# The mixture's routing in the rounds instead of the entrance, and round 1's query stacks from another queue

**Trace summary.** How to read it: one execution, slowest core, us unless ns; L and a number is a source line. 1 busy time by engine, 2 the same in 40 slices (tenths; PEclk the granted TensorE clock), 3 DMA queues, 4 the chain that set the end, 5 groups by cost and what they waited for, 6 DMA issues and landing times.

```text
span 955.6 us, 12667 instructions
## 1 busy us (share of the span) xinstructions
PE 912.9 (96%) x4129; PEld 540.0 (57%) x4129; DVE 630.0 (66%) x1277; ACT 414.6 (43%) x789; POOL 104.7 (11%) x108
## 2 busy tenths in 40 slices
PE   8898899999999999999899999999999998999988
PEld 4747455546757545544876645554676754555445
DVE  6757898864735598883662689886473558888231
ACT  3011276772311357676221237677231135767420
POOL 5321000000321000000420100000032100000000
PEclk9999999999999999999999999999999999999999
DMA  8201698502200488812020168850220047870020
GB/s 256 62 1 23 99 111 104 90 2 88 89 1 1 94 103 116 100 35 90 7 85 1 45 96 113 104 90 3 88 89 0 1 95 99 120 89 2 2 88 22
DMA packets 45472, 64.62 MB, mean 68 GB/s; under 512 B 9910, under 2 KB 33884, under 8 KB 45148
## 3 DMA queue, kind: packets, MB, share of 16 engines
q1 hardware_dynamic: 43800, 63.22, 37.5%
q10 hardware_dynamic: 1412, 0.53, 0.2%
q0 software_dynamic: 192, 0.01, 0.0%
HBM read 25.40 MB, written 2.10 MB: 29 GB/s over the span
## 4 chain that ended last, share of the span: by engine, by line
PE 78%; DVE 10%; issue 4%; ACT 3%; SPq 2%; DMA 1%; POOL 0%; DVEq 0%; ACTq 0%
PE PS L1106 33%; PE PS L1340 12%; PE PS L1300 12%; PE PS L1316 11%; DVE neg_max L980 4%; PE PS L1416 3%; SPq L443 2%; PE PS L1397 1%; DMA KS<-k_parts 1%; PE PS L1154 1%; PE PS L1193 1%; PE PS L1196 1%; PE PS L1194 1%; DVE stats L800 1%; PE PS L1405 1%
## 5 line engine op out<-in xcount | busy, mean ns | idle before, releaser
L980 DVE TENSOR_REDUCE neg_max<-PS 128x1 f32<-128x512 f32 x512 | 322.0, 680 | 43.1 <-PE PS L1300 39.7
L733 ACT ACTIVATE PROB<-PS 128x512 f32<-128x512 f32 x512 | 270.0, 601 | 108.6 <-PE PS L1316 107.7
L1300 PE MATMUL PS<-KS,QS 96*128 96x512 f32 x384 | 172.3, 471 | 8.2 <-DMA KS<-k_parts 4.3
L1316 PE MATMUL PS<-QS,KS 98*128 98x512 f32 x384 | 149.1, 405 | 0.8 <-ACT PROB L733 0.8
L1340 PE MATMUL PS<-PROB,V 128*17 128x512 f32 x1024 | 133.9, 598 | 0.0
L1300 PEld LDWEIGHTS PS<-KS,QS 96*128 96x128 f32 x384 | 70.5, 188 | 102.9 <-DVE neg_max L980 81.3
L535 POOL TENSOR_TENSOR rstd<-var_eps,minus_half 128x2 f32<-128x2 f32 (+1 forms) x40 | 32.1, 803 | 657.6 <-DVE var_eps L810 657.6
L1316 PEld LDWEIGHTS PS<-QS,KS 98*128 98x128 f32 x384 | 72.1, 190 | 23.1 <-ACT PROB L733 13.3
L628 ACT ACTIVATE geluT<-PS 128x512 f32<-128x512 f32 x32 | 19.1, 597 | 104.8 <-PE PS L1106 104.8
L1106 PE MATMUL PS<-actT,W 128*128 128x512 f32 x128 | 57.7, 610 | 1.1 <-ACT actT L665 1.1
L1106 PE MATMUL PS<-W,hT 128*128 128x256 f32 x256 | 56.0, 380 | 0.9 <-DVE hT L923 0.9
(11 more groups left out here) (165 smaller groups left out, 1193.8 us busy)
## 6 DMA issues: line engine op xcount, KB each, us to landing
W<-in_L_xattn_w SPq DMA_DIRECT2D x8, 1024.0 KB, 7.5
QS<-q_parts SPq DMA_DIRECT2D x64, 128.0 KB, 4.6
KS<-k_parts SPq DMA_DIRECT2D x64, 128.0 KB, 4.8
QS<-q_parts SPq DMA_DIRECT2D x64, 64.0 KB, 2.3
KS<-k_parts SPq DMA_DIRECT2D x64, 64.0 KB, 2.3
QS_lent<-q_parts SPq DMA_DIRECT2D x32, 128.0 KB, 4.9
KS_lent<-k_parts SPq DMA_DIRECT2D x32, 128.0 KB, 5.0
x_in<-in_x SPq DMA_DIRECT2D x4, 512.0 KB, 3.6
```

What stands on the lines that cost most here:

```text
L733: act.activation(PROB[:, blk % 2, s % NJ, half, :], PS[:, SCORE_BANK + u % SCORE_BANKS, :], ACT.Exp, scale=KD ** -0.5).then_inc(exped.sem, 1)
L980: nc.vector.tensor_reduce(neg_max[:, g % 2, c:c + 1], PS[:, n % MAX_BANKS, :], AX.X, ALU.max, negate=True).then_inc(max_red.sem, 1)
L1300: pe.matmul(PS[:, n % MAX_BANKS, :], QS[slot][0:ROW_MAX, j, t * P:(t + 1) * P], KS[slot][0:ROW_MAX, j, :], start=True, stop=True).then_inc ...
L1316: pe.matmul(PS[:, SCORE_BANK + u % SCORE_BANKS, :], KS[slot][0:ROWS, j, st * P:(st + 1) * P], QS[slot][0:ROWS, j, :], start=True, stop=Tru ...
```

**Starting point.**

- time, median of 3: 957.34 us
- the profiled execution's own time: 957.36 us
- its span: 955.6 us
- TensorE (PE) busy: 912.9 us, 96%
- VectorE (DVE) busy: 630.0 us, 66%
- ScalarE (ACT) busy: 414.6 us, 43%
- chain that ended last: PE 78%, DVE 10%, issue 4%, ACT 3%, SPq 2%, DMA 1%
- mean granted TensorE clock: 0.996 of full speed

**Task.**

```python
n1 = _ln(x, ln1_g, ln1_b)
mha_probs = softmax(mean(n1, axis=1) @ mha_rw + mha_rb)          # (B, 2): the routing
q = einsum('btd,mdhk->mbhtk', n1, mha_wq) + mha_bq               # k and v alike
scores = einsum('mbhtk,mbhsk->mbhts', q, kk) / sqrt(KD)
attn = softmax(scores)
mha_out = einsum('mbthk,mhkd->mbtd', einsum('mbhts,mbhsk->mbthk', attn, v), mha_wo) + mha_bo
x = x + einsum('mbtd,bm->btd', mha_out, mha_probs)               # the mixture
```

**Patch.** The routing's product goes from step 5 to step 13 and into bank 7. Instead of the sum of all tokens, made by VectorE and spread over 128 columns (`sum_wide`), it takes ScalarE's two half totals as weights, broadcast by a step of zero, so it has four products and no preparation on VectorE. Its exponential stands in ScalarE's loop at `s` = 4, the mixture's weights and bias (`mix_bo`) at `m` = 20. SyncE's queue issues round 1's key stacks after all of round 0's; round 1's query stacks are issued by ScalarE after its second copy of V. Within a tile both query transfers now precede both key transfers.

```diff
-ROUTE_STEP = 5
-ROUTE_BANK = 5
+ROUTE_STEP = 13
+MIX_STEP = 20
+ROUTE_BANK = 7
...
+        def stack_queries(eng, r, tiles):
+
+            g = KD * group(tiles.start, r)
+            n = (KD, 2, (tiles.stop - tiles.start) * T)
+            for block in range(2):
+                src = q_parts[g:g + KD, block, tiles, :].rearrange("p (a j) t -> p a (j t)", a=1).broadcast_to(n)
+                at0 = ROW_PARTS + 2 * KD * block
+                dst = QS[r % RING][at0:at0 + 2 * KD, tiles, :].rearrange("p j t -> p (j t)")
+                eng.dma_start(dst.bitcast(F32), src.bitcast(F32)).then_inc(stacked[r % RING][tiles.stop - 1].sem, 16)
...
                 for j in range(NJ):
                     sp.wait_ge(qk_lo.sem, qk_lo.at(b, 2 * j + 2))
                     sp.wait_ge(qk_hi.sem, qk_hi.at(b, 2 * j + 2))
-                    stack_tiles(0, slice(j, j + 1))
-                    if j == 2:
-                        stack_tiles(1, slice(0, 1))
-                for j in range(1, NJ):
-                    stack_tiles(1, slice(j, j + 1))
+                    stack_queries(sp, 0, slice(j, j + 1))
+                    stack_keys(sp, 0, slice(j, j + 1))
+                for j in range(NJ):
+                    stack_keys(sp, 1, slice(j, j + 1))
...
                 for t in range(2):
                     copy_values(t)
-                act.wait_ge(logits_made.sem, logits_made.at(b, 1))
-                act.activation(mprob[:, :], logits[:, 0:M], ACT.Exp, bias=small[:, 0:1],
-                               accum_out=small[:, 1:2]).then_inc(probs_exp.sem, 1)
+                for j in range(NJ):
+                    act.wait_ge(qk_lo.sem, qk_lo.at(b, 2 * j + 1))
+                    stack_queries(act, 1, slice(j, j + 1))
...
+                    if s == ROUTE_STEP + 3 - LEAD:
+                        act.wait_ge(logits_made.sem, logits_made.at(b, 1))
+                        act.activation(mprob[:, :], logits[:, 0:M], ACT.Exp, bias=small[:, 0:1],
+                                       accum_out=small[:, 1:2]).then_inc(probs_exp.sem, 1)
...
-                dve.wait_ge(actT_made.sem, actT_made.at(b, 4))
-                spread_sum(linked)
...
-                    if m == ROUTE_STEP + 2:
+                    if m == MIX_STEP:
...
-                        if SCORE_BANK + u == ROUTE_BANK:
-                            pe.wait_ge(logits_made.sem, logits_made.at(b, 1))
-                        elif SCORE_BANK + u in VALUE_BANKS:
+                        if SCORE_BANK + u in VALUE_BANKS:
...
+                    if g == 2:
+                        pe.wait_ge(logits_made.sem, logits_made.at(b, 1))
...
                     if m == ROUTE_STEP:
 
-                        pe.wait_ge(sum_wide_made.sem, sum_wide_made.at(b, 1))
-                        product(PS[:, ROUTE_BANK, 0:M], lambda k: sum_wide[:, k, :], lambda k: RW[:, k, :], ND).then_inc(route_done.sem, 1)
+                        pe.wait_ge(max_copied.sem, max_copied.at(b, 1))
+                        product(PS[:, ROUTE_BANK, 0:M], lambda n: half_sum[:, n // 2, n % 2:n % 2 + 1].broadcast_to((P, P)),
+                                lambda n: RW[:, n // 2, :], 2 * ND).then_inc(route_done.sem, 1)
```

More of the change, by code:

```diff
@@ L83 @@
 NCOLS = sum(n for _, n in VECTORS)
-DVE_LINKS = 45
+DVE_LINKS = 44
 FRONT_LINKS = 10
@@ L309, in build @@
         xf_made = count("xf_made", 2)
-        sum_wide_made = count("sum_wide_made", 2)
+        sum_wide_made = count("sum_wide_made", 1)
         route_done = count("route_done", 2)
@@ L379, in shifted, with stack_keys @@
             return [(dst, src) for dst, src in ((slice(n, P), slice(0, P - n)), (slice(0, n), slice(P - n, P))) if dst.stop > dst.start]
+        def stack_queries(eng, r, tiles):
[6 more added lines that the diff above has]
+                eng.dma_start(dst.bitcast(F32), src.bitcast(F32)).then_inc(stacked[r % RING][tiles.stop - 1].sem, 16)
+        def stack_keys(eng, r, tiles):
+            g = KD * group(tiles.start, r)
+            src = k_parts[g:g + KD, :, tiles, :].rearrange("p a j t -> p a (j t)")
+            for block in range(2):
+                at0 = ROW_PARTS + 2 * KD * block
+                dst = KS[r % RING][at0:at0 + 2 * KD, tiles, :].rearrange("p j t -> p (j t)")
+                eng.dma_start(dst.bitcast(F32), src.bitcast(F32)).then_inc(stacked[r % RING][tiles.stop - 1].sem, 16)
         def col(name, i):
@@ L431, in stack_rounds @@
                     sp.dma_start(dst[0:ROW_PARTS, :, :].bitcast(F32), QS_own[0:ROW_PARTS, 0, :, :].bitcast(F32)).then_inc(lent_made.sem, 16)
[L433 to L443, removed]
                 for j in range(NJ):
@@ L461, in stack_rounds @@
                             sp.wait_ge(max_stacked[0].sem, max_stacked[0].at(b, 16))
-                        stack_tiles(r, tiles)
+                        stack_queries(sp, r, tiles)
+                        stack_keys(sp, r, tiles)
                 if after is not None:
@@ L1120, in route_experts @@
                 pe.wait_ge(actT_made.sem, actT_made.at(b, 6))
-                pe.wait_ge(sum_wide_made.sem, sum_wide_made.at(b, 2))
+                pe.wait_ge(sum_wide_made.sem, sum_wide_made.at(b, 1))
                 product(PS[:, 7, 0:E], lambda k: sum_wide[:, k, :], lambda k: FRW[:, k, :], ND).then_inc(route_done.sem, 1)
```

**Estimate beforehand.** TensorE bounds most of the span, but a stack's transfer, then VectorE, where the change acts. Net 0.8 us in each of three rows, nothing in row 0: 2.4 us of 957.34, gain rounded down, gives 955.3 us, range 952 to 958.8.

**Effect.** Run time went up by 2.2%.

The changed kernel took 978.38 us (median of four, 975.99 to 983.21) against 957.78 us for the kernel before in the same comparison: ratio 1.0225, 95% interval 1.0195 to 1.0255. It is slower by about 20.6 us, where 2 us less was forecast and 958.8 us was the top of the range.

A forecast was written before the change was run, and what follows sets the result against it.

The forecast's parts named there:

- The entrance gets shorter: From a row's entrance to step nine: VectorE could get there up to 2.5 us earlier, of which 1.3 us remain.
- The maxima leave about 0.4 us later than before: ScalarE's eight issues end near 341.3, so the issue of round 0's maxima comes near 342, 0.4 us later.
- They land near 344.4: Round 0's maxima land near 344.4, about when scoring, at 346.14 before, would now start.
- A late start of scoring costs only its own length: Worst case: ScalarE's eight issues start scoring over a microsecond late per row, doubled product fully paid: about 962 us.
- The doubled routing product and the softmax cost 0.5 us a row: Product in its new place, four 128-row pieces instead of two, about 2 us of TensorE; with softmax priced at 0.5 us.
- No price for ScalarE's delayed copies and exponentials: ScalarE's eight issues were named as holding up the values' copies only in the slower case; the net has no such term.

The follow-up runs named there:

- routing half alone: The changed kernel with round 1's query stacks back on SyncE in the old order, the routing still moved: 958.43 us, ratio 1.0006.

**Why the prediction was wrong.**

The main cause of the 20.6 us: in each of the four batch rows the small transfer that carries round 0's maxima into the query stack leaves ScalarE too late, because ScalarE is issuing eight query transfers. It is sent about 2.5 to 2.8 us after its data are ready and lands another 4.1 to 5.0 us later; by its packets it takes 1.2 to 2.7 us longer than in the kernel before. TensorE waits for it, 1.5 to 2.3 us in each row, and its granted clock then falls to half: 0.50 (1.2 GHz) for nearly 10 us of batch row 1's round. With this transfer issued by SyncE, ahead of round 2's stacks, and everything else of the change kept, the kernel took 956.34 us, ratio 0.9999 to the kernel before. With the transfer alone made late in the kernel before, it took 971.58 us, ratio 1.0145.

Point by point:

- **The entrance gets shorter: right.** Counted from the row's first stack, the forecast had the product of step nine, the first maxima product of round 1, 0.6 us earlier (339.8 against 340.36); it came 1.0 us earlier. With the maxima sent by SyncE the stretch from the first stack to the first scoring product is 5.4 us shorter than before over four rows.
- **The maxima leave about 0.4 us later than before: nearly right.** Counted from the row's first stack they left 0.6 us later (346.78 less 4.56 is 342.22, against 341.59). The eight issues took 6.61 us where eight of 0.64 make 5.1, but they began 0.6 us sooner than forecast. The maxima themselves were ready 2.1 us sooner than before and stood for 2.75 us.
- **They land near 344.4: wrong, and the first step that failed.** The forecast gave the transfer of the maxima 2.45 us, the duration of a key stack's. The maxima's took 4.33 us in this row, 4.1 to 5.0 us over the four rows, and 3.4 to 5.8 us where it was sent late with nothing ahead of it in its queue. Size and shape are not the reason: in the kernel before the same transfer had its last packet 1.7 to 2.3 us after the issue, in all four rows, and where both are known the landing follows that packet by 0.3 to 0.6 us. So 2.45 us was fair for the moment at which it used to be sent, and scoring (346.14) had nearly 2 us of room, an estimate from these figures. It did not hold for the later moment. The change took eight issues off SyncE's queue, and the forecast did not ask what SyncE would then send sooner: round 2's stacks, 128 KB each, left 3.4 us sooner from the row's first stack and were under way when the maxima were sent. In the traces of seven kernels, four rows each, the last packet of the maxima came 1.7 to 2.7 us after the issue in the sixteen rows with at most one of these stacks under way, and 2.9 to 5.4 us after it in the twelve with three or four. The Trainium skill bears on this transfer in "DMA: Bandwidth & Descriptors", under why a DMA increments its semaphore by 16: the number of DMA engines a transfer is split over is the largest up to 16 that divides the slowest dimension of both sides. The destination here has two rows, which by that rule gives two engines, an estimate. The trace agrees as far as it shows: 2 packets of 4 bytes belong to this transfer, 16 to a query stack's.
- **A late start of scoring costs only its own length: wrong, and the larger miss.** The forecast priced the worst case as a delay of a microsecond or so per row and the doubled product, 962 us in all. No term stood for the clock. The late start itself was 0.3 to 1.6 us a row over before, and 1.7 to 2.5 us a row over the kernel in which SyncE sends the maxima, since the gain of the entrance is lost with it; the halved clock made the stretch behind it, from the first scoring product to the first product with V, 9.5 to 11.0 us long instead of the 7.2 to 7.4 of the kernel with the routing moved and the queues left as they were. With two idle-filling matmuls in the wait the clock stayed at 1.00, that stretch fell to 7.3 to 7.7 us, and the kernel took 965.87 us, ratio 1.0093 against 1.0225. So about 1.3 percent, some 12.6 us, is the clock, give or take 0.5 percent, and 0.9 percent the late arrival with what the two matmuls cost themselves. "TensorE: Matmul & The Clock Gate" in the Trainium skill, under HAM oscillation, describes a kernel in which TensorE waits for a DMA and the next matmuls start at half clock; the trace agrees in that, at 0.50 after a wait of 1.6 us.
- **The doubled routing product and the softmax cost 0.5 us a row: right.** With the routing half alone the stretch around them grew by 0.5 to 0.7 us, and the kernel took 958.43 us, ratio 1.0006. The product itself was priced too high, at about 2 us of TensorE; its eight matmuls took 0.95 us there. No loss is left with the routing alone. That half saves 0.4 to 1.3 us a row before scoring and gives most of it back.
- **No price for ScalarE's delayed copies and exponentials: right.** Its last copies of V and its first exponentials were as late relative to its issues in the kernel with SyncE sending the maxima, and nothing was lost.

A separate run put the queries on ScalarE's queue, behind the routing's exponential, and left the routing where it was: 971.73 us. There TensorE waited 9.4 us in sum for round 1's query stacks and not for the maxima. The same queue can thus hurt through whichever of its transfers is needed first. Since the two halves alone give ratios of 1.0006 and 1.0138 and both together 1.0225, they do not simply add: where the queries stand in ScalarE's program decides which transfer is late.

What stays open is why the transfer of the maxima gets slow. That it goes with round 2's stacks under way holds in all 28 rows, but no run moved those stacks alone. In the kernel before, over all 32 transfers of maxima, the last packet came 1.7 to 4.6 us after the issue, and always 1.7 us in the last round of a row.

**What to carry to other kernels.**

Before an engine is given more DMAs to issue, list what it issues afterwards and find the slack of each of those transfers. An absence of waits in the trace bounds a transfer's duration only from above; its packets tell more. List also what the relieved engine will now send sooner: a duration holds for the traffic in which it was read, and here the same 16 KB transfer had its last packet after 1.7 to 2.3 us before the change and after 3.4 to 4.4 us behind it. A short new wait of TensorE ahead of dense work must be priced with the clock: here 1.6 us of waiting were followed by nearly 10 us at half clock, and that second part was the greater.

**What the hardware showed beyond what was expected.**

- The granted clock went from 1.00 to 0.50 after a stretch in which TensorE had been 54% busy (2.33 of 4.30 us) with a gap of 1.6 us at its end. It stayed full in all four rows when two matmuls filled the gap, and behind a wait of 0.8 us that nothing filled, in row 0 of the kernel in which only the maxima were sent late.
- Transfers got slower together, whatever their size. In batch row 1 of the changed kernel ScalarE's first five query stacks of 64 KB landed 2.8 to 3.2 us after their issues, its last three, issued after SyncE had begun round 2's 128 KB stacks, 4.65 to 5.38 us after them, and the 16 KB of maxima 4.33 us.
- A DMA issue is not of constant length to the engine: in batch row 1 ScalarE's eight took 5.74 us in one kernel and 6.61 us in another. Over the whole changed kernel their median was 0.62 us, close to the 0.64 us that the forecast used, and the longest 1.44 us.
